# Experts computed on their chosen rows only, in sorted groups of 128

### What does this kernel compute?

```python
def _L1_ffn_ref(X, Wg, bg, W1, W2, W3):
    E, S, H = (8, 2, 512)
    logits = jnp.einsum('btd,de->bte', X, Wg) + bg
    topv, topi = jax.lax.top_k(logits, S)
    w = jax.nn.softmax(topv, axis=-1)
    xs = X[:, :, None, :] * w[..., None]
    out = X
    for e in range(E):
        h = jax.nn.silu(jnp.einsum('btsd,dh->btsh', xs, W1[e])) * jnp.einsum('btsd,dh->btsh', xs, W3[e])
        y = jnp.einsum('btsh,hd->btsd', h, W2[e])
        mask = (topi == e)[..., None]
        out = out + jnp.where(mask, y, 0.0).sum(axis=2)
    return out
...
x = x + jnp.tanh(g_ffn[1]) * _L1_ffn_ref(_layernorm(x, axis=-1), ...)
```

### Which lines change?

After the selection, a table of the place of every (token, choice) pair is built: the rank of each pair within its expert comes from two matmuls with a triangle and with ones, the groups of 128 that each expert needs are counted, and each expert begins at a fresh group. Two tokens' choices make 2048 pairs, so at most 16 + 7 = 23 groups. The scaled token rows are scattered to DRAM by 16 indirect DMAs, one for each tile of 128 tokens and each choice, and loaded back in order. All weights of the 8 experts stay in SBUF. For each of the 23 groups GpSimd copies the two up weights of the group's expert, which it reads from the table, to a fixed place; TensorE transposes the group, runs eight up matmuls and four down matmuls of 128 columns, and the result is stored to DRAM. When all groups are stored, 16 indirect DMAs fetch each token's two rows, which are added.

```diff
+ROOMS = 2 * TILES + EXPERTS - 1
...
         @block.sync
...
+            sp.dma_start(xs_dram.rearrange("(b p) n -> p b n", p=P),
+                         d["zero"][:, 0:DIM].unsqueeze(1).to_broadcast([P, ROOMS, DIM])).then_inc(zero_stored, 16)
+            sp.dma_start(w1[:, :, :], d["w1"].rearrange("e p n -> p e n")).then_inc(w1_loaded, 16)
+            sp.dma_start(w3[:, :, :], d["w3"].rearrange("e p n -> p e n")).then_inc(w1_loaded, 16)
+            sp.dma_start(w2[:, :, :, :].rearrange("p e c n -> p (e c) n"), d["w2"].rearrange("e (c p) n -> p (e c) n", p=P)).then_inc(w2_loaded, 16)
+            sp.wait_ge(scattered, 16 * 2 * TILES)
+            sp.dma_start(xs[:, 0:4, :], xs_dram[0:4 * P].rearrange("(b p) n -> p b n", p=P)).then_inc(rooms_loaded, 16)
+            sp.wait_ge(rooms_loaded, 16)
+            sp.dma_start(xs[:, 4:ROOMS, :], xs_dram[4 * P:ROOMS * P].rearrange("(b p) n -> p b n", p=P)).then_inc(rooms_loaded, 16)
+            for n in range(ROOMS):
+                sp.wait_ge(y_ready, n + 1)
+                sp.dma_start(ys_dram[n * P:(n + 1) * P, :], ys[:, n, :]).then_inc(y_stored, 16)
...
+        @block.gpsimd
...
+            pool.wait_ge(zero_stored, 16)
+            pool.wait_ge(xw_ready, 2)
+            for k in range(2):
+                for t in range(TILES):
+                    pool.indirect_dma_start(xs_dram, bass.IndirectOffsetOnAxis(ap=idx[:, k, t:t + 1], axis=0), xw[:, k, t, :], None).then_inc(scattered, 16)
+            pool.wait_ge(w1_loaded, 32)
+            pool.wait_ge(table_ready, 1)
+            for n in range(ROOMS):
+                e = expert_of(pool, n)
+                if n >= 2:
+                    pool.wait_ge(up_done, n - 1)
+                for i, w in enumerate((w1, w3)):
+                    pool.tensor_copy(wr[:, n % 2, i, :], w[:, bass.ds(e, 1), :].rearrange("p o n -> p (o n)")).then_inc(w_staged, 1)
+            pool.wait_ge(y_stored, 16 * ROOMS)
+            for t in range(TILES):
+                for k in range(2):
+                    pool.indirect_dma_start(yg[:, k, t, :], None, ys_dram, bass.IndirectOffsetOnAxis(ap=idx[:, k, t:t + 1], axis=0)).then_inc(
+                        gathered if t < TILES // 2 else g_half, 16)
...
+            for n in range(ROOMS + 1):
+                if n < ROOMS:
+                    act.wait_ge(up_done, n + 1)
+                    if n >= 2:
+                        act.wait_ge(h_ready, n - 1)
+                    act.activation(sg[:, n % 2, :], psU[0][n % 2][:, :], ACT.Silu).then_inc(sg_ready, 1)
+                if n:
+                    act.wait_ge(down_done, n)
+                    act.activation(ys[:, n - 1, :], psY[:, (n - 1) % 2 * HALF:(n - 1) % 2 * HALF + DIM], ACT.Copy).then_inc(y_ready, 1)
...
+            for n in range(ROOMS + 1):
+                if n < ROOMS:
+                    dve.wait_ge(turned, n + 1)
+                    dve.tensor_copy(xT[:, n % 2, :], psX[:, n % 2 * HALF:n % 2 * HALF + P]).then_inc(xT_ready, 1)
+                if n:
+                    m = n - 1
+                    dve.wait_ge(sg_ready, m + 1)
+                    if m >= 2:
+                        dve.wait_ge(down_done, m - 1)
+                    dve.tensor_tensor(hT[:, m % 2].rearrange("p c n -> p (c n)"), sg[:, m % 2, :], psU[1][m % 2][:, :], ALU.mult).then_inc(h_ready, 1)
             dve.wait_ge(gate_ready, 1)
...
+            for i, signal in enumerate((gathered, g_half)):
+                dve.wait_ge(signal, 16 * TILES)
+                ts = slice(i * TILES // 2, (i + 1) * TILES // 2)
+                order(dve.tensor_tensor(yg[:, 0, ts, :], yg[:, 0, ts, :], yg[:, 1, ts, :], ALU.add))
+                order(dve.tensor_tensor(xn[:, ts, :], xn[:, ts, :], yg[:, 0, ts, :], ALU.add))
+                order(dve.scalar_tensor_tensor(x[:, ts, :], xn[:, ts, :], tgate[:, 1:2], x[:, ts, :], ALU.mult, ALU.add))
...
+            pe.wait_ge(w2_loaded, 16)
+            pe.wait_ge(table_ready, 1)
...
+            def turn(n):
+                pe.wait_ge(rooms_loaded, 16 if n < 4 else 32)
+                if n >= 2:
+                    pe.wait_ge(xT_ready, n - 1)
+                pe.transpose(psX[:, n % 2 * HALF:n % 2 * HALF + P], xs[:, n, :], ident[:, :]).then_inc(turned, 1)
+
+            def down(n):
+                e = expert_of(pe, n)
+                pe.wait_ge(h_ready, n + 1)
+                if n >= 2:
+                    pe.wait_ge(y_ready, n - 1)
+                for c in range(ECH):
+                    last = pe.matmul(psY[:, n % 2 * HALF:n % 2 * HALF + DIM], hT[:, n % 2, c, :],
+                                     w2[:, bass.ds(e, 1), c, :].rearrange("p o n -> p (o n)"), start=(c == 0), stop=(c == ECH - 1))
+                last.then_inc(down_done, 1)
+
+            turn(0)
+            for n in range(ROOMS):
+                if n + 1 < ROOMS:
+                    turn(n + 1)
+                pe.wait_ge(w_staged, 2 * n + 2)
+                pe.wait_ge(xT_ready, n + 1)
+                if n >= 2:
+                    pe.wait_ge(h_ready, n - 1)
+                for i in range(2):
+                    for c in range(ECH):
+                        last = pe.matmul(psU[i][n % 2][:, c * P:(c + 1) * P], wr[:, n % 2, i, c * P:(c + 1) * P], xT[:, n % 2, :], start=True, stop=True)
+                last.then_inc(up_done, 1)
+                if n:
+                    down(n - 1)
+            down(ROOMS - 1)
```

More of the change, by code:

```diff
@@ L1264, in sem @@
             return ctx.enter_context(nc.semaphore(pre + name))
-        wscratch = nc.dram_tensor(pre + "wscratch", (EXPERTS, TOK), F32, kind="Internal").ap()
+        xs_dram = nc.dram_tensor(pre + "xs_rooms", (ROOMS * P, DIM), F32, kind="Internal").ap()
+        ys_dram = nc.dram_tensor(pre + "ys_rooms", (ROOMS * P, DIM), F32, kind="Internal").ap()
         xn = sb("xn", [P, TILES, DIM])
@@ L1274, in experts @@
         tri = sb("tri", [P, EXPERTS, EXPERTS])
+        before = sb("before", [P, P])
+        ones = sb("ones", [P, P])
+        steps = sb("steps", [P, EXPERTS + ROOMS])
+        rooms_at = steps[:, EXPERTS:EXPERTS + ROOMS]
         xnT = sb("xnT", [P, TOK])
@@ L1281, in experts @@
         ex = sb("ex", [P, TILES, EXPERTS])
[L1282 to L1287, removed]
-        sg = sb("sg", [P, 2, HALF])
[L1289 to L1292, removed]
@@ L1293, in experts @@
-        acc = ps("acc", [P, TOK])
-        psT = ps("psT", [P, TOK])
-        loaded, own = sem("loaded"), sem("own")
+        pre_a = sb("pre_a", [P, TILES, EXPERTS])
+        pre_b = sb("pre_b", [P, TILES, EXPERTS])
+        tot = sb("tot", [P, EXPERTS])
+        hits = sb("hits", [P, EXPERTS, EXPERTS])
+        nb = sb("nb", [P, EXPERTS])
+        start = sb("start", [P, EXPERTS])
+        slot = sb("slot", [P, TILES, EXPERTS])
+        near = sb("near", [P, 2, TILES, EXPERTS])
+        dest = sb("dest", [P, 2, TILES])
@@ new lines, in experts @@
+        wt = sb("wt", [P, 2, TILES])
+        idx = sb("idx", [P, 2, TILES], mybir.dt.uint32)
+        owner = sb("owner", [1, ROOMS, EXPERTS])
+        ofroom = sb("ofroom", [1, ROOMS])
+        table = sb("table", [1, ROOMS], I32)
+        w1 = sb("w1", [P, EXPERTS, EHID])
+        w3 = sb("w3", [P, EXPERTS, EHID])
+        w2 = sb("w2", [P, EXPERTS, ECH, DIM])
+        wr = sb("wr", [P, 2, 2, EHID])
+        xw = sb("xw", [P, 2, TILES, DIM])
+        xs = sb("xs", [P, ROOMS, DIM])
+        xT = sb("xT", [P, 2, P])
@@ new lines, in experts @@
+        sg = sb("sg", [P, 2, HALF])
+        hT = sb("hT", [P, 2, ECH, P])
+        ys = sb("ys", [P, ROOMS, DIM])
+        yg = sb("yg", [P, 2, TILES, DIM])
+        psU = [[ps(f"ps{i}{j}", [P, HALF]) for j in range(2)] for i in range(2)]
+        psX = ps("psX", [P, TOK])
+        psY = ps("psY", [P, TOK])
+        loaded, own, consts = sem("loaded"), sem("own"), sem("consts")
+        w1_loaded, w2_loaded, zero_stored, rooms_loaded = sem("w1_loaded"), sem("w2_loaded"), sem("zero_stored"), sem("rooms_loaded")
@@ L1297, in experts @@
         var_ready, sd_ready, gate_ready = sem("var"), sem("sd"), sem("gate")
         xn_ready, xnT_done, xnT_ready, logit_done = sem("xn"), sem("xnT_done"), sem("xnT_ready"), sem("logit_done")
-        dif_ready, ex_ready, w_ready, wT_done, wT_ready = sem("dif"), sem("ex"), sem("w"), sem("wT_done"), sem("wT_ready")
-        w_stored, e_loaded, e_free = sem("w_stored"), [sem("e_loaded0"), sem("e_loaded1")], sem("e_free")
-        xw_ready, up_done, sg_ready, h_ready = sem("xw"), sem("up_done"), sem("sg"), sem("h")
@@ L1302, in experts @@
-        accS_ready, out_done = sem("accS"), sem("out_done")
-        UNITS = ECH * 2
+        dif_ready, ex_ready, sel_ready, rank_done, tot_ready, tot_done = (
+            sem("dif"), sem("ex"), sem("sel"), sem("rank_done"), sem("tot"), sem("tot_done"))
+        table_ready, xw_ready, scattered = sem("table"), sem("xw"), sem("scattered")
+        w_staged, turned, xT_ready, up_done, sg_ready, h_ready, down_done, y_ready, y_stored, gathered, g_half = (
```

(91 more changed lines are left out.)

### What did one profiled run look like?

One profiled execution on the slowest core, in us unless ns is written; L12 is line 12 of the kernel. 1 busy time (PEld: TensorE's weight loads), 2 busy tenths in 40 slices (PEclk: granted clock), 3 DMA queues, 4 the chain that ended last, 5 costly groups with the idle time before them and its releaser, 6 DMA issues. The chain is left out here.

```text
span 2060.5 us, 34471 instructions
## 1 busy us (share of the span) xinstructions
PE 1721.3 (84%) x9988; PEld 619.5 (30%) x10028; DVE 861.0 (42%) x1053; ACT 1265.5 (61%) x1526; POOL 509.8 (25%) x1062
## 2 busy tenths in 40 slices
PE   6899999999999999247656664599999999957997
PEld 3311111111111111025444443333333333343343
DVE  5305610100101010657767674366666666743323
ACT  4799999999999999135555453444444444401221
POOL 2333333333333333011111110333233344300000
PEclk9999999999999999567877786799999999978999
DMA  6661252000000000400000002600000000011110
GB/s 173 108 128 53 31 68 33 0 0 0 0 0 0 0 0 0 113 16 11 16 11 11 11 11 50 181 0 0 0 0 0 0 0 0 0 32 47 51 58 28
DMA packets 50865, 63.98 MB, mean 31 GB/s; under 512 B 11168, under 2 KB 41994, under 8 KB 49762
## 3 DMA queue, kind: packets, MB, share of 16 engines
q1 hardware_dynamic: 50818, 63.43, 13.3%
HBM read 50.98 MB, written 6.67 MB: 28 GB/s over the span
## 5 line engine op out<-in xcount | busy, mean ns | idle before, releaser
L400 ACT ACTIVATE a_probs<-a_psS 128x1536 f32<-128x1536 f32 x544 | 735.4, 1458 | 20.9 <-PE a_psS L639 19.7
L647 PE MATMUL a_acc<-a_probs,a_VS 128*32 128x512 f32 x3264 | 436.0, 606 | 0.0
L639 PE MATMUL a_psS<-a_QT,a_KT 64*128 64x512 bf16 x1638 | 327.6, 385 | 30.8 <-ACT a_probs L400 27.5
L1809 DVE TENSOR_TENSOR c_ring<-c_ring 128x1024 f32<-128x1024 f32 x160 | 235.4, 1502 | 114.1 <-ACT c_ring L1696 114.1
L516 DVE COPY a_accS<-a_acc 128x512 f32<-128x512 f32 x8 | 5.5, 692 | 642.3 <-PE a_acc L647 642.3
L1696 ACT ACTIVATE c_ring<-c_psS 128x1024 f32<-128x1024 f32 x176 | 179.8, 1021 | 91.5 <-PE c_psS L1914 54.0
L326 POOL COPY a_VS<-a_V 128x36 f32 x408 | 89.4, 219 | 438.0 <-PE a_acc L647 438.0
L639 PEld LDWEIGHTS a_psS<-a_QT,a_KT 64*128 64x128 bf16 x1638 | 60.4, 93 | 436.1 <-ACT a_probs L400 190.7
L1908 PE MATMUL c_psS<-c_QP,c_KT 64*128 64x512 f32 x712 | 189.9, 633 | 0.4 <-issue 0.4
L1953 PE MATMUL c_acc<-c_ring,c_VS 128*64 128x512 f32 x704 | 172.2, 606 | 2.2 <-ACT c_ring L1696 2.2
L322 POOL COPY a_KT<-a_K 128x256 bf16 x408 | 153.3, 403 | 60.8 <-PE a_psS L639 57.6
(11 more groups left out here) (336 smaller groups left out, 2084.0 us busy)
## 6 DMA issues: line engine op xcount, KB each, us to landing
a_K<-a_k_parts SPq DMA_DIRECT2D x36, 208.0 KB
a_K<-in_full_mask SPq DMA_DIRECT2D x4, 1664.0 KB, 13.6
c_mask<-in_full_mask SPq DMA_DIRECT2D x1, 6656.0 KB, 29.1
d_w<-in_d_w SPq DMA_DIRECT2D x24, 256.0 KB, 3.5
a_k_parts<-a_K SPq DMA_DIRECT2D x11, 384.0 KB, 2.7
b_vs<-b_v SPq DMA_DIRECT2D x32, 128.0 KB, 2.3
d_wb<-d_wscratch SPq DMA_DIRECT2D x8, 512.0 KB, 5.2
a_K<-a_tail SPq DMA_DIRECT2D x6, 416.0 KB
```

What stands on the lines that cost most here:

```text
L400: act.activation(probs[:, k, :], psS[k % 2][:, :], ACT.Exp).then_inc(exps, 1)
L639: last = pe.matmul(psS[k % 2][:, r * HALF:(r + 1) * HALF], KT[rows, c, j // 2, :], QT[rows, half, j // 2, :], start=True, stop=True)
L647: last = pe.matmul(acc[SLOT * j:SLOT * (j + 1), half, :], VS[:, c, SLOT * j:SLOT * (j + 1)], probs[:, b // 3, b % 3 * HALF:(b % 3 + 1) * H ...
L1809: dve.tensor_tensor(dsum[:, :, cols], dsum[:, :, cols], probs[:, s, :, cols], ALU.add).then_inc(summed, 1)
```

### What were the times without the change?

| | us |
|---|---|
| median of 3 runs | 2061.25 (2061.22 to 2061.62) |
| profiled execution: its own time | 2062.32 |
| profiled execution: span | 2060.5 |
| TensorE busy in the span | 1721.3 (84%) |
| VectorE busy | 861.0 (42%) |
| ScalarE busy | 1265.5 (61%) |
| GpSimd busy | 509.8 (25%) |

### Faster or slower?

New time over old: 0.9669, so faster.

The kernel takes 1993.02 us, the median of 4 runs (1992.09 to 1994.52), against 2061.27 us before; the ratio is 0.9669 with a 95% interval of 0.9652 to 0.9686, so it is 68 us faster. The profiled execution took 1993.31 us, with a span of 1991.1 us.

What follows compares the result with a forecast made beforehand. TensorE was taken to bound the expert loop: start at 1896, 23 rounds at 4.2 us (97 us) to near 1993, then store 2.5, gathers 21, landing and sums 4, output 4.5, giving 2025 us against 2060.5; range 1985 to 2070.

Steps and rivals of the forecast that it cites:

- The direction: Whole kernel: claimed to become faster, 2025 us, with chance 0.78; slower had 0.17, within 0.2% had 0.05.
- that TensorE binds both loops: Expert stage: TensorE sets the pace, busy 142.14 of 152.00 us before; GpSimd's work in the new rounds stays hidden.
- the price of a round: New expert loop: 4.2 us for each of 23 rounds, 97 us in all.
- the transpose: Each round of the new loop: one transpose on TensorE, about 0.15 us.
- a loop that began 2.5 us earlier: Front of the new loop: scatters, their landing and first group loads take 27 us from 1869, start at 1896.
- an end: After the loop, near 1993: last store 2.5 us, 16 gathers 21, landing and sums 4, output 4.5.
- The gap: Each round: TensorE's table read, behind a full queue of matmuls, estimated to leave 0.8 us of gap.
- The 0.272 us of a matmul: New loop's 128-column matmuls: 0.272 us each, from the preceding projection's 64 in 17.4 us; twelve take 3.3 us.
- The granted clock: New loop: if gaps keep TensorE's clock at the lower level, a round takes some 7.5 us, time about 2100 us.
- The 16 scatters: Before the loop: 16 scatters issued by GpSimd one after another, estimated at 1.3 us each.
- the gathers: After the loop: 16 gathers, 21 us; at 2.5 us each, gathers and scatters would give back all the gain.
- GpSimd's two weight copies: Each round: two copies of 128x512, about 1.3 us a round, claimed to be hidden.

### Why was the prediction right in direction and half in size?

The forecast was 2025 us, 36 us less than before; the kernel takes 1993.02 us, 68 less. The main cause of the 68 us is that TensorE multiplies fewer columns (a column is one token's row sent through a 128x128 weight). Its loop went from 192 matmuls of 512 columns to 23 rounds of twelve of 128 and a transpose, and from 181.5 to 67.7 us, 114 us less. With the number of rounds put back to 64, which is the old number of columns, the new loop took 182.0 us and the kernel 2105.17 us: without the skipped rows the change is a loss of 46 us, the price of the routing at the two ends of the loop.

The direction, and that TensorE binds both loops, were right: in a steady stretch of the loop after, it is busy for 52.90 of 52.90 us.

The failed step is the price of a round, put at 4.2 us (3.3 for twelve matmuls at 0.272, 0.15 for the transpose, 0.8 of gap for reading the table), where 2.79 was measured. Over 23 rounds it made the loop 97 us instead of 67.7, and that is 29 of the 34 us by which the forecast span, 2025 us against 1991.1, lay too high. The other 5 are a loop that began 2.5 us earlier and an end about 2 us shorter than forecast. Two terms were too large, together by 31 us, and the transpose by 1; the first round, at half clock, and the loop's end took 3.5 us back (67.7 against 23 times 2.79).

- The gap, 0.8 us a round or 18 us in all, put there without a row of the kernel before, is nil. The size was not far off, but the overlap was wrong. With eight reads a round in place of one the kernel took 2087.37 us, and its trace has one read 0.64 us after the other. In the changed kernel the one read of a round begins 0.2 us before the up matmuls, while all 1.79 us of them are still to run, and is hidden. The prediction said itself that the read stands behind a full queue, and then charged it. The Trainium skill ("TensorE: Matmul & The Clock Gate", section "Architectural detail: the array is 16× 32×32, not 1× 128×128") says that TensorE's queue holds 64 instructions; by that, a round's eight up matmuls, 32 records with their weight loads, fit whole into it, and the trace agrees: the sequencer is at the read before the first of them runs, and there is no idle time with one read.
- The 0.272 us of a matmul came from a stretch of the stage before, whose mean granted clock was 0.83. At full clock it is 0.224 us (1.79 for eight), 13 us less over the loop; the later part of the same stretch, at full clock, has 0.22. The clock of a stretch stands in the profile in the same row as its busy time.

The other terms held. The granted clock was 1.00 from the second round to the end of the loop; only the first round, after 34 us in which TensorE was idle, ran at 0.50 (3.5 us for its eight up matmuls). The 16 scatters came 1.26 us apart and the gathers 1.25, against 1.3 estimated, and as the kernel before has no indirect DMA from which to read that, the fit is luck so far as the rows go; the loop began at 1893.5 against 1896, and 29.9 us followed it against about 32. GpSimd's two weight copies (0.61 us each) were hidden, and the weights had landed: the DMA engines' busy share was 1.06 from 1860 to 1865 us and 0.24 in the 5 us after, 28 us before the loop, and GpSimd's first copies of them began at 1889.28 us, right behind its last scatter.

The routing is priced by a run that leaves the sorting out and sends the same bytes by plain DMAs: 1960.72 us, 32 us less. An indirect DMA of 128 rows took 2.2 us from issue to landing when scattering and 2.5 when gathering. The Trainium skill ("DMA: Bandwidth & Descriptors", section "Anatomy of one DMA — SWDGE (gpsimd) path") gives 2.0 us and bytes / 436e3 for one, which for 64 KB is an estimate of 2.15 us, and the trace agrees on the scatters; for the gathers the measured 2.5 decides. But landings overlap; what adds up here is the distance of 1.26 us between issues, 20 us for sixteen.

### What carries over to other kernels?

Computing only the chosen rows pays by the columns that it takes from the engine that binds, less the routing, a price that was the same with 23 rounds and with 64: here 114 us against 45, of which 32 are indirect DMAs issued one after another. Take the time of a matmul from a stretch at the clock that the new loop will have, and charge an engine's register read only where its queue has run dry. Here a single read behind 1.79 us of queued matmuls cost nothing; eight in a row left 3.0 to 3.3 us of idle time in a round at full clock, and the granted clock fell to 0.80 as well.

### What did the runs show of the hardware?

- At full clock a float32 matmul of 128x128 with a new weight each time takes 0.224 us in a row, a little over a quarter of the 0.86 us of one with 512 columns (its two records in the kernel before). The weight-load records, about 0.19 us each and two to a matmul, overlap the matmuls, so changing the weight at every 128 columns cost 0.04 us for 512 columns.
- Reading one word of a table from SBUF into a register of TensorE took 0.64 us from one read to the next, by the run with eight of them; 0.30 us of it is the load.
- The loads of the stage reached 397 GB/s between 1850 and 1855 us, with 6 MB of weights in three large DMAs and a store of zeros under way.
